# One graph attention layer: the last tail split over two PSUM banks and two engines, its column steps fused, and SyncE's last wait moved

**Profile.** How to read it: one execution, slowest core, us unless ns; L and a number is a source line. 1 busy time by engine, 2 the same in 40 slices (tenths; PEclk the granted TensorE clock), 3 DMA queues, 4 the chain that set the end, 5 groups by cost and what they waited for, 6 DMA issues and landing times.

```text
span 187.1 us, 2684 instructions
## 1 busy us (share of the span) xinstructions
PE 149.8 (80%) x780; PEld 84.1 (45%) x780; DVE 127.8 (68%) x493; ACT 85.9 (46%) x344; POOL 60.3 (32%) x123
## 2 busy tenths in 40 slices
PE   0489998049999999999999999999898988784000
PEld 0379998024556555654444454444353333231000
DVE  0799994779999640089829579737788448684742
ACT  2147998149600000326880226790235596156550
POOL 4496000004888421034502824610003304610400
PEclk9999999955999999999999999999999999999555
DMA  4999999999999999999999999999999999977011
GB/s 136 331 260 212 215 215 215 210 215 212 215 212 213 215 214 216 208 215 213 213 215 214 214 214 215 211 215 213 214 212 216 211 212 216 210 129 300 36 56 58
DMA packets 11103, 38.06 MB, mean 203 GB/s; under 512 B 1232, under 2 KB 1872, under 8 KB 11088
## 3 DMA queue, kind: packets, MB, share of 16 engines
q0 software_dynamic: 9648, 33.56, 89.8%
q1 hardware_dynamic: 1296, 4.19, 6.0%
q10 hardware_dynamic: 144, 0.13, 0.3%
HBM read 69.34 MB, written 2.10 MB: 382 GB/s over the span
## 4 chain that ended last, share of the span: by engine, by line
PE 49%; DMA 27%; ACT 9%; DVE 9%; issue 2%; POOL 1%; DVEq 0%
PE acc L1078 39%; DMA raw<-in_adj_t_dram 25%; PE spare L1065 3%; DMA xs<-in_x_dram 3%; ACT acc L913 2%; PE Z L1027 2%; PE acc L1027 2%; DVE masks L669 2%; PE acc L1018 2%; DVE z L677 1%; PE Z L1010 1%; ACT split L922 1%; ACT E L550 1%; DVE masks L807 1%; PE Z L609 1%
## 5 line engine op out<-in xcount | busy, mean ns | idle before, releaser
L1078 PE MATMUL acc<-masks,split 128*128 128x512 bf16 x512 | 117.2, 384 | 5.4 <-DVE masks L807 5.4
L1078 PEld LDWEIGHTS acc<-masks,split 128*128 128x128 f16 x512 | 50.2, 101 | 64.3 <-DVE masks L807 9.2
L807 DVE TENSOR_SCALAR masks<-raw,w_bf 128x1024 bf16<-128x1024 bf16 (+1 forms) x160 | 59.5, 431 | 16.2 <-DMA raw<-in_adj_t_dram 12.2
L624 POOL DMA_DIRECT2D raw<-in_adj_t_dram x63 | 45.4, 742 | 72.9 <-DVE masks L807 64.8
L550 ACT ACTIVATE E<-y 128x127 f32<-128x127 f32 x60 | 17.7, 299 | 7.3 <-DVE y L387 7.1
L373 DVE RECIPROCAL s_rden<-Z 128x4 f32<-128x4 f32 (+1 forms) x10 | 1.7, 176 | 17.4 <-PE Z L609 17.4
L557 ACT ACTIVATE accS<-acc,hmean 128x512 f32<-128x512 f32 (+1 forms) x10 | 5.5, 597 | 16.6 <-PE acc L1078 16.6
L977 ACT ACTIVATE hmean<-spare 128x1 f32<-128x1 f32 x1 | 0.2, 172 | 27.6 <-PE spare L1065 27.6
L550 ACT ACTIVATION_READ_ACCUMULATOR E<-y 128x1 f32 x60 | 11.4, 190 | 0.0
L1065 PEld LDWEIGHTS spare<-c_gr,H 128*128 128x128 f32 x64 | 10.1, 200 | 2.5 <-issue 0.3
L582 ACT ACTIVATE y<-y,s_f 128x128 f32<-128x128 f32 x32 | 9.9, 390 | 2.9 <-DVE s_f L419 1.7
(11 more groups left out here) (156 smaller groups left out, 147.1 us busy)
## 6 DMA issues: line engine op xcount, KB each, us to landing
raw<-in_adj_t_dram POOLq DMA_DIRECT2D x63, 512.0 KB, 32.9
xs<-in_x_dram SPq DMA_DIRECT2D x4, 512.0 KB, 7.2
out_dram<-xs SPq DMA_DIRECT2D x3, 512.0 KB, 3.6
raw<-in_adj_t_dram POOLq DMA_DIRECT2D x4, 128.0 KB, 46.3
out_dram<-xs SPq DMA_DIRECT2D x2, 256.0 KB, 2.4
masks<-in_weights_dram ACTq DMA_DIRECT2D x1, 128.5 KB, 5.2
```

Source lines behind the costliest of these rows:

```text
L624: eng.dma_start(raw[:, tile % SLOTS, :], adj_t[tile]).then_inc(raw_in[tile % SLOTS], 16)
L807: ins = eng.tensor_scalar(out=by_block(masks, tile % MASKS, c_i)[:, j, :], in0=by_block(raw, tile % SLOTS, c_i)[:, j, :], scalar1=0.0, sca ...
L1078: ins = nc.tensor.matmul(sums[c_i][:, I], part[:, b, :], m[:, I], start=(part is hi and b == 0), stop=(part is lo and b == NB - 1))
```

**Starting point.**

| | us |
|---|---|
| time, median of 3 runs | 188.74 (188.48 to 189.08) |
| profiled execution's own time | 188.9 |
| its span in the profile | 187.1 |
| PE busy | 149.8 (80%) |
| DVE busy | 127.8 (68%) |
| ACT busy | 85.9 (46%) |
| DMA, mean | 203 GB/s |
| wait for the last stores' landing, SyncE | 1.7 |

**Reference program.**

```python
h = jnp.maximum(_layernorm(x), 0.0)
# _L0_gnn_ref(h, adj, 1, W_gcn, W_att, a_att), c = 1:
logx = logmap0(h, c)
Wx = logx[:, 1:] @ W_gcn
tmp = jnp.concatenate([jnp.zeros((N, 1)), Wx], axis=1)
h_in = logmap0(proj(expmap0(tmp, c), c), c)
h = h_in @ W_att
e = h @ a_att[:F_] + (h @ a_att[F_:]).T
att = jax.nn.softmax(jnp.where(adj > 0, e, MASK_FILL), axis=1)
emb = proj(jax.nn.elu(att @ h), c)
out = expmap0(jax.nn.sigmoid(logmap0(emb, c)), c)
return x + out
```

**Patch.**

- The two last tiles are loaded in pieces (2 and 4; before, only the last one, in 4).
- In chunk 4 each 512-column matmul becomes two of 256 columns, in two PSUM banks, so four matmuls for a block. ScalarE copies the first half of the sums, VectorE the second, each when its half is complete.
- In every tail but GpSimd's part, the elu is written as max(exp(min(z, 0)) - 1, z): VectorE makes min(z, 0) straight from PSUM with a fused step ahead of the Exp, and the step after the Exp is one fused one instead of two.
- The column steps between the logarithms take an inverse root from ScalarE and a step of refinement instead of reciprocals; the reciprocal of the last exponential is a second Exp on ScalarE.
- In the last tail, VectorE multiplies the second half of the rows by the factor `f`, so that ScalarE has one Exp for that half; the last Exp of the sigmoid is in two halves, and VectorE sums the squares of three of the four blocks.
- ScalarE's order puts phase 6 of chunk 3 ahead of phase 0 of chunk 4, and phase 8 of chunk 3 ahead of phase 2 of chunk 4.
- The last store becomes two, one for each half of the chunk. SyncE waits for the stores inside the branch and behind it, not ahead of it.

The core of the diff; left out are names of semaphores and buffers, and GpSimd's part of the same column steps.

```diff
@@ -38,6 +38,8 @@
 OFFSET = [0, 0, 0, 8, 0]
 ROOM = 12
 WIDE_N = 3
+LAST = TILES - 1
+PIECES = {LAST - 1: 2, LAST: 4}
...
@@ -92,7 +95,7 @@
 
 SCALAR_ORDER = [(c, phase) for c in range(2) for phase in PHASES]
 SCALAR_ORDER += [(2, phase) for phase in range(6)] + [(3, 0), (2, 6), (3, 1), (2, 7), (3, 2), (2, 8)]
-SCALAR_ORDER += [(3, 3), (3, 4), (3, 5), (4, 0), (3, 6), (4, 1), (3, 7), (4, 2), (3, 8)]
+SCALAR_ORDER += [(3, 3), (3, 4), (3, 5), (3, 6), (4, 0), (3, 7), (4, 1), (3, 8), (4, 2)]
 SCALAR_ORDER += [(4, phase) for phase in range(3, 9)]
...
@@ -203,7 +206,8 @@
 
 
         sums = [acc[c % 2][:, :, :].rearrange("p h i -> p (h i)") for c in range(WIDE_N)]
-        sums += [acc[1][:, 0, :], acc[1][:, 1, :]]
+        sums += [acc[1][:, 0, :], None]
+        last_sums = [acc[0][:, h, 0:HALF // 2] for h in range(2)]
 
 
         x_in = [sem(f"x_in{g}") for g in range(XG)]
...
@@ -283,16 +289,20 @@
 
 
             eng.wait_ge(block_masked, NB)
-            for c in range(CHUNKS):
+            for c in range(CHUNKS - 1):
                 eng.wait_ge(tail_dve[c], V["o1"])
                 if c in POOLED:
                     eng.wait_ge(tail_pool[c], G["col0"])
                 B = slice(FIRST[c], FIRST[c] + CHUNK[c])
                 eng.dma_start(out_blocks[:, B, :], xs[:, B, :]).then_inc(stored, 16)
+            for h in range(2):
+                eng.wait_ge(tail_dve[-1], V[f"o{h}"])
+                B = slice(FIRST[-1] + 2 * h, FIRST[-1] + 2 * h + 2)
+                eng.dma_start(out_blocks[:, B, :], xs[:, B, :]).then_inc(stored, 16)
             eng.wait_ge(wide_done, 1)
             go = eng.value_load(wide[0:1, 0:1], min_val=0, max_val=1)
-            eng.wait_ge(stored, 16 * CHUNKS)
             with eng.If(go == 1):
+                eng.wait_ge(stored, 16 * (CHUNKS + 1))
                 eng.dma_start(xs[:, :, :], x_blocks).then_inc(x_again, 16)
 
                 def unit(u, pieces):
@@ -323,7 +333,8 @@
                     eng.wait_ge(g_dve, u * NV + NV)
                     eng.dma_start(out_blocks[:, u * SLIM_B:u * SLIM_B + SLIM_B, :],
                                   xs[:, u * SLIM_B:u * SLIM_B + SLIM_B, :]).then_inc(stored, 16)
-                eng.wait_ge(stored, 16 * (CHUNKS + UNITS))
+                eng.wait_ge(stored, 16 * (CHUNKS + 1 + UNITS))
+            eng.wait_ge(stored, 16 * (CHUNKS + 1))
 
 
         main = [(tail_dve[c], tail_act[c], tail_mm[c], 0, 0, 0) for c in range(CHUNKS)]
...
@@ -351,12 +362,13 @@
             def step(ins, steps=1):
                 ins.then_inc(td, steps)
 
-            def square_sums(source, sums, blocks):
+            def square_sums(source, sums, blocks, count=True):
                 for b in blocks:
                     ins = eng.scalar_tensor_tensor(out=sqo[:, b, 1:D], in0=source[:, b, 1:D], scalar=1.0,
                                                    in1=source[:, b, 1:D], op0=ALU.mult, op1=ALU.mult,
                                                    accum_out=s[sums][:, b:b + 1])
-                step(ins)
+                if count:
+                    step(ins)
 
             rows = xs[:, bass.ds(block0, n), :]
 
@@ -368,11 +380,16 @@
                 step(ins, steps)
 
             if 0 in stages:
-                for h in range(2):
+                for h, blocks in enumerate(halves_of):
                     eng.wait_ge(tm, mb + (h + 1))
-                    step(eng.reciprocal(s["rden"][:, h * n // 2:(h + 1) * n // 2], Z[:, h, 0:n // 2, 0]))
+                    B = slice(blocks[0], blocks[-1] + 1)
+                    step(eng.reciprocal(s["rden"][:, B], Z[:, h, 0:n // 2, 0]))
+                    own(f"rden{h}")
+
+                    step(eng.scalar_tensor_tensor(out=Eo[:, B, :], in0=Z[:, h, 0:n // 2, :], scalar=0.0,
+                                                  in1=s["rden"][:, B].to_broadcast([P, n // 2, D]),
+                                                  op0=ALU.min, op1=ALU.mult))
                 for h, blocks in enumerate(halves_of):
-                    own(f"rden{h}")
                     B = slice(blocks[0], blocks[-1] + 1)
                     step(eng.tensor_tensor(yo[:, B, :], Z[:, h, 0:n // 2, :],
                                            s["rden"][:, B].to_broadcast([P, n // 2, D]), op=ALU.mult))
@@ -380,12 +397,10 @@
 
                 for h, blocks in enumerate(halves_of):
                     eng.wait_ge(ta, ab + A[f"e{h}"])
+                    own(f"z{h}")
                     B = slice(blocks[0], blocks[-1] + 1)
-                    step(eng.tensor_scalar(out=Eo[:, B, :], in0=Eo[:, B, :], scalar1=1.0, scalar2=-1.0,
-                                           op0=ALU.min, op1=ALU.add))
-                    own(f"em{h}")
-                    step(eng.tensor_tensor(yo[:, B, :], yo[:, B, :], Eo[:, B, :], op=ALU.max),
-                         2 if h == 1 and lean else 1)
+                    step(eng.scalar_tensor_tensor(out=yo[:, B, :], in0=Eo[:, B, :], scalar=-1.0, in1=yo[:, B, :],
+                                                  op0=ALU.add, op1=ALU.max), 2 if h == 1 and lean else 1)
                 if not lean:
                     own("y1")
                     square_sums(yo, "q", halves_of[1])
@@ -394,62 +409,72 @@
                 own("q1")
                 step(eng.tensor_scalar(out=spo[:, 0, :], in0=s["q"], scalar1=NORM2_MIN, scalar2=ROOT_SCALE,
                                        op0=ALU.max, op1=ALU.mult))
-                step(eng.tensor_scalar(out=spo[:, 1, :], in0=s["q"], scalar1=1.0, scalar2=None, op0=ALU.add))
+                step(eng.tensor_scalar(out=spo[:, 1, :], in0=s["q"], scalar1=Q_MIN, scalar2=None, op0=ALU.max))
+                step(eng.tensor_scalar(out=spo[:, 2, :], in0=s["q"], scalar1=Q_MIN, scalar2=1.0,
+                                       op0=ALU.max, op1=ALU.add))
             if 3 in stages:
 
+
                 eng.wait_ge(ta, ab + A["exp1"])
-                step(eng.reciprocal(sp_ro, sp_eo))
-                own("re")
-                step(eng.tensor_tensor(sp_ro, spo, sp_ro, op=ALU.mult))
-                own("quot")
-                step(eng.tensor_tensor(sp_so, sp_eo, sp_ro, op=ALU.add))
+                own("one_q")
+                step(eng.tensor_tensor(sp_ro, spo, sp_eo, op=ALU.mult))
+                own("prod")
+                step(eng.scalar_tensor_tensor(out=sp_no, in0=sp_ro, scalar=-0.5, in1=sp_eo,
+                                              op0=ALU.mult, op1=ALU.mult))
+                own("near")
+                step(eng.scalar_tensor_tensor(out=sp_so[:, 1:3, :], in0=sp_no[:, 1:3, :], scalar=1.5,
+                                              in1=sp_ro[:, 1:3, :], op0=ALU.add, op1=ALU.mult))
                 own("root")
-
-                step(eng.tensor_scalar(out=s["u"], in0=sp_so[:, 1, :], scalar1=0.5, scalar2=-1.0,
-                                       op0=ALU.mult, op1=ALU.add))
-                step(eng.tensor_scalar(out=s["m"], in0=sp_so[:, 0, :], scalar1=HALF_ROOT, scalar2=S_EPS,
-                                       op0=ALU.mult, op1=ALU.max))
-                own("m")
-                step(eng.scalar_tensor_tensor(out=s["w"], in0=s["u"], scalar=EPS, in1=s["m"],
-                                              op0=ALU.max, op1=ALU.add))
-                step(eng.reciprocal(s["ryn"], sp_so[:, 0, :]))
+                step(eng.tensor_tensor(s["w"], sp_so[:, 1, :], sp_so[:, 2, :], op=ALU.add))
+                step(eng.scalar_tensor_tensor(out=s["ryn"], in0=sp_no[:, 0, :], scalar=1.5, in1=sp_eo[:, 0, :],
+                                              op0=ALU.add, op1=ALU.mult))
             if 4 in stages:
                 eng.wait_ge(ta, ab + A["ln_w"])
                 own("ryn")
-                step(eng.scalar_tensor_tensor(out=s["f"], in0=s["acosh"], scalar=-1.0 / HALF_ROOT,
-                                              in1=s["ryn"], op0=ALU.mult, op1=ALU.mult))
+                step(eng.scalar_tensor_tensor(out=s["f"], in0=s["acosh"], scalar=-1.0 / TAIL_ROOT,
+                                              in1=s["ryn"], op0=ALU.mult, op1=ALU.mult), 2 if lean else 1)
+                if not lean:
+                    own("f")
+                    B = slice(n // 2, n)
+                    step(eng.tensor_tensor(yo[:, B, :], yo[:, B, :], s["f"][:, B].to_broadcast([P, n // 2, D]),
+                                           op=ALU.mult))
             if 5 in stages:
 
                 if not lean:
+                    eng.wait_ge(ta, ab + A["sig0"])
+                    square_sums(sigo, "ssq", halves_of[0], count=False)
                     eng.wait_ge(ta, ab + A["sig"])
-                    square_sums(sigo, "ssq", halves_of[1])
+                    square_sums(sigo, "ssq", halves_of[1][1:])
                     own("half")
                 eng.wait_ge(ta, ab + A["ssq0"])
                 step(eng.tensor_scalar(out=s["ns"], in0=s["ssq"], scalar1=NORM2_MIN, scalar2=ROOT_SCALE,
```

(160 more changed lines are left out.)

24 lines of the change are left out of this document (11 added, 13 removed).

**After the run.** Run time went down by 1.6%.

The changed kernel takes 185.72 us (185.66 to 185.87, 6 runs) against 188.77 us before: ratio 0.984 (0.983 to 0.985), 3.05 us less. The profiled execution took 185.87 us at a span of 184.0 us; the span before was 187.1 us.

What follows compares the result with a forecast made beforehand. The adjacency stream sets the pace to about 168 us, then a tail of short dependent steps. Terms 0.6 + 0.3 - 0.1 + 0.4 + 0.2 + 0.1 + 0.2 + 0.1 + 0.8 = 2.6 us less: 186.1 us, range 185.3 to 187.4.

Steps and rivals of the forecast that it cites:

- The last but one tile in two pieces: Last tail's start: TensorE starts earlier and ends about one block, 0.5 us, behind the last mask; 0.6 us less.
- Copy in two halves and the min ahead of the Exp: Last tail: the 0.84 us copy becomes two halves side by side, min precedes the Exp; together 0.3 us less.
- Column steps between the logarithms: Last tail: the 0.20 us reciprocal and five steps behind it, to the logarithm, become four; about 0.4 us less.
- the third one: Last tail: the third column step costs 0.1 us.
- Exps of the sigmoid: Last tail: Exps of 1.28 us for four blocks become two of 0.32 and one of about 0.42; 0.2 us less.
- split sums: Last tail: the split sigmoid and sums give 0.1 us.
- second Exp for the last reciprocal: Last tail: a second Exp in place of the last reciprocal gives 0.2 us.
- ScalarE's new order costs nothing: ScalarE before 169.84 us: chunk 3's squares go into its idle stretch and should cost the last tail nothing.
- SyncE takes its branch while the stores are under way: End of span: with the branch taken during the wait for stores, 0.8 us of about 1 us after landing goes.
- The smaller last store: End of the kernel: the smaller last store gives 0.1 us.
- The strongest way to slower: Chunk 4: weight loads of about 101 ns not hiding behind 114 ns matmuls; about 194 us, held unlikely; slower overall 0.04.

**Why the prediction was right, and where its sum was not.**

The forecast was 186.1 us; measured were 185.72, that is 3.05 us less than before where 2.6 were expected. The stream of adjacency tiles stayed nearly as it was (the last mask ended at 168.71 us before and 0.20 us later after), and all of the gain lies behind it, as forecast.

The measured gain has two halves. The chain of the last tail, from the last matmuls to the last result row, ends 1.63 us earlier, where 1.7 were forecast. The stretch from the last row to the end of the program fell by 1.45 us, from 3.65 to 2.20 us, where 0.9 were forecast, and its largest part was in no term of the forecast: before, VectorE's branch over the skipped path brought a fetch of 8 KB of instructions just when the last store's data started, and one of the 16 parts of the store ended 0.75 us late. With VectorE's branch alone put behind the stores, by one wait more ahead of it, the kernel before took 188.14 us instead of 188.85, and no part was late.

Point by point:

- **The last but one tile in two pieces, 0.6 us: too much.** The step said that TensorE would then end one block behind the last mask. It ended at 169.58 us, 0.67 behind it and 0.23 earlier than before. With that tile whole the changed kernel took 186.06 us, so the pieces are worth 0.27 to 0.34 us by the times and 0.20 by the trace. VectorE was writing chunk 2's rows until 165.6 us and made the first mask of that tile at 165.51 instead of 165.76; TensorE starts only 0.27 us earlier, and runs 32 matmuls without a gap, 3.67 us.
- **Copy in two halves and the min ahead of the Exp, 0.3 us: the sum right.** The first Exp of the elu comes 0.61 us earlier, 0.23 us more than the copy, and the first column step 0.64 us. The changed kernel with the elu in its old form took 185.81 us, not to be told from 185.72; in its trace the stretch from the first reciprocal to the first column step is 0.12 us longer. The fused form could not give more: VectorE does the min from PSUM (0.42 us for 256 columns), then the scaled rows, then the max, without a gap, and its own sums of squares end the stretch.
- **Column steps between the logarithms, 0.4 us, less 0.1 us for the third one: right.** Before, they took 1.60 us from the reciprocal to the Exp of the sigmoid (1.16 of it to the logarithm, where the forecast read 1.14), now 1.24 us (0.80); the third step cost 0.07 us.
- **Exps of the sigmoid, 0.2, split sums, 0.1, second Exp for the last reciprocal, 0.2 us: right, a little low.** From the first Exp of the sigmoid to the second column step it is 2.95 us instead of 3.43, which is 0.48 for the first two together; the last columns and the start of the rows gave 0.21 us.
- **ScalarE's new order costs nothing: it gains.** With the old order the changed kernel took 186.26 us (186.01 to 186.65), 0.40 to 0.54 more; 0.2 us of that are in the trace, where the copy of the sums starts at 169.67 instead of 169.46. With the 0.20 us of the pieces this about makes up the 0.38 us by which the copy starts earlier.
- **SyncE takes its branch while the stores are under way, 0.8 us: twice too much.** With SyncE's wait for the stores put back ahead of its branch the changed kernel took 186.15 us, 0.29 to 0.43 more; the wait moved alone in the kernel before gave 0.35 us. The forecast put the end of the span about 1 us behind the landing and took 0.8 us of that for the branch. In the trace before, 0.74 us lie between the end of SyncE's wait and the end of the span. SyncE needs 0.47 us from a branch behind its wait to its drain, the closing record of its program, and 0.16 us from the closing branch that is left when the large one was taken before; the 0.2 to 0.3 us behind the drain stay. The Trainium skill, "Advanced Engine Details and Errata", section "Control Flow Timing", gives a compare-and-branch about 108 ns. The record of a branch is 38 to 76 ns here, but the time from its start to the engine's next record is 0.16 to 0.62 us, and it is this that the kernel pays.
- **The smaller last store, 0.1 us: too little.** With one last store of 256 KB in place of two of 128 KB the changed kernel took 186.02 us, 0.16 to 0.30 more, and its last data landed 0.29 us later behind the last row.
- **The late part of the last store, no term at all: 0.7 us.** With 0.36 us for the moved wait and 0.29 for the split store in the traces, its 0.75 us make up the 1.45 us, with 0.05 us between. In three variants of the kernel before that keep the fetch beside the store it was 0.55 to 0.57 us.

The strongest way to slower, weight loads that do not hide behind matmuls of 256 columns, did not come: 32 matmuls took 3.67 us, 115 ns each, with their loads of 98 ns beside them.

So the total came out near partly by luck: two terms that were too large, 0.6 for 0.2 to 0.34 us and 0.8 for about 0.4 us, stood against the smaller store, ScalarE's order and the late part of the store, which were too small or missing. Why the changed kernel has no fetch beside its last stores is open: the moved wait alone kept it, and one store instead of two did not bring it back.

**What to carry to other kernels.**

Read the last microseconds behind the last row by themselves: take the landing of the last store apart into its data and its slowest part, and look what else is on the DMA engines just then; a branch over a long skipped path can bring a fetch of instructions 1.0 to 1.2 us later. Keep such a fetch off the last store: putting the branch behind the store gave 0.71 us here, putting it far ahead was not tried. Let only the wait for the stores stand last. Ahead of a fused or split step, ask which engine ends the stretch: the elu's new form gave only 0.12 us by the trace, because VectorE has no gap there.

**What the runs showed of the hardware that was not expected.**

- An instruction fetch of 8 KB can hold up one of the 16 parts of a store of 256 KB: beside the store the fetch took 568 to 756 ns, and that part ended 0.55 to 0.75 us behind the 15 others, in four profiles of kernels like the one before. With the fetch moved behind the store by a later branch the parts ended within 0.16 us. That the two share one DMA engine is inferred; the trace does not name the engines.
- The fetch begins 1.19 to 1.20 us behind VectorE's branch in five kernels, and another 1.03 to 1.09 us behind SyncE's. The engine does not wait for it: VectorE's drain comes 0.62 us after its branch.
- 18 more instructions in ScalarE's program moved one earlier fetch by 6 us and left the one beside the store where it was. In the changed kernel no fetch follows VectorE's branch, though one begins 0.13 us ahead of it; from the branch to the drain it is then 0.24 us instead of 0.62. Why VectorE's branch brings a fetch in one kernel and not in the other stays open.
- Matmuls of 256 columns run at 115 ns with a new weight load of 98 ns for each, against 227 ns for 512 columns.
- ScalarE's copy of the sums began 0.34 us behind the record of its wait out of 1.90 us of idleness, and 0.06 us behind it out of 0.33 us. Why stays open.
